# Three score slots and a ring of two PSUM banks in an attention kernel in float32

## The diff under test

PSUM is laid out anew: three score slots in banks 0 to 5, and a ring of two banks, 6 and 7. The output of a set has no bank of its own any more and takes a place in the ring. The scores of step j + 3 are issued behind the transposes of step j. The 64 matmuls of a set's output are issued together behind the first step of the next set. From step 14 on, the exponentials rotate through three buffers (the third is staging space of the queries). Projections are issued whole, in the third step of a set. The banks of the projections at the start of a batch move accordingly. Small hunks on the banks of x1, on waits of the value projection and on the end of the statistics are left out below.

```diff
@@ -466,18 +466,14 @@
     STEPS = HEADS * NT
     SETS = GROUPS * NT
     PARTS = 3
-    T_LAG = 2
-    R_LAG = HG - 1 + T_LAG
-    AV_LAG = R_LAG + 1
-    BURSTS = 2
-    BURST_STEPS = HG // BURSTS
-    O_LAG = AV_LAG + HG
-    W_LAG = O_LAG + 1
-    S_LAG = W_LAG + 3
+    SLOTS = 3
+    PROJ_AT = 2
+    STATS_IN = 6
+    T_LAG = SLOTS
+    THIRD_FROM = 14
     POOL_SHARE = 3
     ACT_ONLY = HG - 1
-    RING_BANK, RING = 4, 3
-    O_BANK = 7
+    RING_BANK, RING = 2 * SLOTS, 2
     with ExitStack() as ctx:
         q_parts = sb(ctx, "q_parts", [P, HEADS, N], F32R)
@@ -555,20 +551,29 @@
             return probsT[:, g % 2, :].rearrange("p (h k q) -> p h k q", h=HG, k=NT)
+        def slot_bank(i):
+            return 2 * (i % SLOTS)
+
         def slot(i):
-            return psum[:, 2 * (i % 2):2 * (i % 2) + 2, :].rearrange("p a n -> p (a n)")
-
-
+            return psum[:, slot_bank(i):slot_bank(i) + 2, :].rearrange("p a n -> p (a n)")
+
+        def probs_of(i):
+            if i >= THIRD_FROM and i % 3 == 2:
+                return q1_staged[:, 0, :]
+            return probs[:, i % 3 if i >= THIRD_FROM else i % 2, :]
+
+        def turned_before(i):
+            return i - 2 if i < THIRD_FROM else i - 3
         ring = []
-        for i in range(STEPS + T_LAG):
-            if i >= T_LAG:
-                ring += [("even", i - T_LAG), ("odd", i - T_LAG)]
-            if i >= R_LAG and (i - R_LAG) % HG == 0:
-                ring.append(("recip", (i - R_LAG) // HG))
-            if i >= W_LAG + HG * (SETS - NT) and (i - W_LAG) % HG == 0:
-                ring.append(("proj", (i - W_LAG) // HG - (SETS - NT)))
-        ring += [("proj", NT - 2), ("proj", NT - 1)]
+        for j in range(STEPS):
+            s, hh = divmod(j, HG)
+            ring += [("even", j), ("odd", j)]
+            if hh == 0 and s >= 1:
+                ring += [("recip", s - 1), ("o", s - 1)]
+            if hh == PROJ_AT and s >= SETS - NT + 2:
+                ring.append(("proj", s - 2 - (SETS - NT)))
+        ring += [("recip", SETS - 1), ("proj", NT - 2), ("o", SETS - 1), ("proj", NT - 1)]
         def wait_taken(engine, b, kind, i):
             s, hh = divmod(i, HG)
@@ -584,8 +589,8 @@
-        qk_banks = [ring_bank("recip", SETS - 1), O_BANK, ring_bank("proj", NT - 2), ring_bank("proj", NT - 1),
-                    RING_BANK, RING_BANK + 1, O_BANK, RING_BANK + 2]
+        qk_banks = [0, 1, 4, 5, RING_BANK, RING_BANK + 1, RING_BANK, RING_BANK + 1]
+        x1_banks = [2, 3, 4, 5]
         def taken_before(bank, f):
...
@@ -791,9 +796,12 @@
                 def exponentiate(i):
                     act.wait_ge(masked, at(b, STEPS, i + 1))
+                    if i == THIRD_FROM:
+                        for head in range(HG, HEADS):
+                            wait_placed(act, head, b + 1)
                     if i >= 2:
-                        act.wait_ge(turned, at(b, 2 * STEPS, 2 * (i - 1)))
-                    act.activation(probs[:, i % 2], slot(i), ACT.Exp, bias=far[:, i:i + 1], scale=-1.0,
+                        act.wait_ge(turned, at(b, 2 * STEPS, 2 * turned_before(i) + 2))
+                    act.activation(probs_of(i), slot(i), ACT.Exp, bias=far[:, i:i + 1], scale=-1.0,
                                    accum_out=sums[:, i // HG, i % HG:i % HG + 1]).then_inc(probs_ready, 1)
                 def take_recip(s):
@@ -803,19 +811,20 @@
                     act.activation(recipT[:, s % 2], psum[:, ring_bank("recip", s), 0:P], ACT.Copy) \
                        .then_inc(recipT_ready, 1)
-                for i in range(STEPS + T_LAG):
-                    if i >= T_LAG:
-                        take_even(i - T_LAG)
+                for i in range(STEPS + 2):
+                    if i >= 2:
+                        take_even(i - 2)
                     for f in late.get(i, ()):
                         qk_high(b, f)
-                    if i >= T_LAG and (i - T_LAG) % HG == ACT_ONLY:
-                        take_odd(i - T_LAG)
+                    if i >= 2 and (i - 2) % HG == ACT_ONLY:
+                        take_odd(i - 2)
                     if i < STEPS:
                         exponentiate(i)
-                    if i >= R_LAG and (i - R_LAG) % HG == 0:
-                        take_recip((i - R_LAG) // HG)
+                    if i >= HG + 2 and (i - 2) % HG == 0:
+                        take_recip((i - 2) // HG - 1)
                     if i >= STEPS and not last:
                         x1_high(b + 1, i - STEPS)
+                take_recip(SETS - 1)
             front(0)
             with act.Fori(0, B - 1) as b:
...
@@ -897,8 +906,8 @@
                     if s >= 1:
                         dve.wait_ge(o_lo_ready, at(b, SETS, s))
                     dve.wait_ge(av_done, at(b, SETS, s + 1))
-                    dve.tensor_tensor(o_full[:], psum[:, O_BANK, 0:P], recipT[:, s % 2], ALU.mult)
-                    dve.tensor_tensor(outputT(s // NT, s % NT)[0], psum[:, O_BANK, 0:P], recipT[:, s % 2], ALU.mult) \
+                    dve.tensor_tensor(o_full[:], psum[:, ring_bank("o", s), 0:P], recipT[:, s % 2], ALU.mult)
+                    dve.tensor_tensor(outputT(s // NT, s % NT)[0], psum[:, ring_bank("o", s), 0:P], recipT[:, s % 2], ALU.mult) \
                        .then_inc(o_ready, 1)
                 def residual(t):
@@ -908,22 +917,21 @@
                     dve.tensor_tensor(h[:, t, :], psum[:, ring_bank("proj", t), 0:D], h[:, t, :], ALU.add) \
                        .then_inc(h_ready, 1)
-                for i in range(STEPS + T_LAG):
-                    if i >= O_LAG and (i - O_LAG) % HG == 0:
-                        output((i - O_LAG) // HG)
+                for i in range(STEPS + 2):
                     if i < STEPS:
                         add_mask(i)
                     for f in late_low.get(i, ()):
                         qk_low(b, f)
-                    if i > W_LAG + HG * (SETS - NT) and (i - W_LAG - 1) % HG == 0:
-                        residual((i - W_LAG - 1) // HG - (SETS - NT))
+                    if i >= 2 * HG - 1 and i % HG == HG - 1:
+                        output(i // HG - 1)
                     if i % HG == 0 and i >= HG:
                         reciprocals(i // HG - 1)
-                    if i >= T_LAG and (i - T_LAG) % HG != ACT_ONLY:
-                        take_odd(i - T_LAG)
-                    if i >= S_LAG + HG * (SETS - NT) and (i - S_LAG) % HG == 0:
-                        statistics(b, (i - S_LAG) // HG - (SETS - NT))
-                output(SETS - 2)
+                    if i >= 2 and (i - 2) % HG != ACT_ONLY:
+                        take_odd(i - 2)
+                    if i >= HG * (SETS - NT + 2) + PROJ_AT + 2 and (i - 2) % HG == PROJ_AT:
+                        residual((i - 2) // HG - 2 - (SETS - NT))
+                    if i >= HG * (SETS - NT + 3) + 1 and (i - 1) % HG == 0:
+                        statistics(b, (i - 1) // HG - 3 - (SETS - NT))
                 if not last:
                     x1_low(b + 1, 0)
                     x1_low(b + 1, 1)
...
@@ -983,15 +991,10 @@
                 if f in (0, 2):
                     pe.wait_ge(x1T_lo_ready, at(b, XF, DC * (half + 1)))
-                if f >= 4:
+                if f >= 6:
                     pe.wait_ge(qk_lo_ready, at(b, QF, taken_before(qk_banks[f], f)))
-                elif after is not None:
-                    if f == 0:
-                        pe.wait_ge(recipT_ready, at(after, SETS, SETS))
-                    elif f == 1:
-                        pe.wait_ge(o_ready, at(after, SETS, SETS))
-                    else:
-                        pe.wait_ge(h_ready, at(after, NT, NT - 3 + f))
+                elif f == 4 and after is not None:
+                    pe.wait_ge(h_ready, at(after, NT, NT))
                 outs, cols = slice(g * P, (g + 1) * P), slice(half * BANK, (half + 1) * BANK)
                 for dc in range(DC):
                     terms = split_terms(w_hi[:, WQ + which, dc, outs], w_lo[:, WQ + which, dc, outs],
...
@@ -1034,10 +1039,12 @@
                         wait_placed(pe, head, b + 1)
                     if i < 2:
                         pe.wait_ge(v_ready, at(b, VF, 2 * i + 2))
+                    elif i == 2:
+                        pe.wait_ge(qk_lo_ready, at(b, QF, 4))
                     else:
-                        pe.wait_ge(probs_ready, at(b, STEPS, i - 1))
+                        pe.wait_ge(probs_ready, at(b, STEPS, i - SLOTS + 1))
                     for half in range(HALVES):
-                        ins = pe.matmul(psum[:, 2 * (i % 2) + half, :], q_parts[0:PARTS * HD, head, qt * P:(qt + 1) * P],
+                        ins = pe.matmul(psum[:, slot_bank(i) + half, :], q_parts[0:PARTS * HD, head, qt * P:(qt + 1) * P],
                                         k_parts[0:PARTS * HD, head, half * BANK:(half + 1) * BANK], start=True, stop=True)
                     ins.then_inc(scores_done, 1)
@@ -1051,6 +1058,8 @@
```

(69 more changed lines are left out.)

## The computation

```python
x = _layernorm(x + (adj @ x) @ W0 + b0)          # per batch, x: (1024, 256)
q = (x @ Wq + bq).reshape(b, n, 8, 32)           # k and v likewise
scores = jnp.einsum('bqhd,bkhd->bhqk', q, k) / jnp.sqrt(jnp.float32(32))
scores = scores + (1.0 - adj)[None, None, :, :] * -1000000000.0
attn = jax.nn.softmax(scores, axis=-1)
out = jnp.einsum('bhqk,bkhd->bqhd', attn, v).reshape(b, n, d)
x = _layernorm(x + out @ Wo + bo)
```

## Baseline

| | before |
|---|---|
| median of the runs | 1540.43 us |
| profiled execution, its own time | 1539.64 us |
| span of its trace | 1537.5 us |
| TensorE matmuls busy | 1465.2 us (95%) |
| TensorE weight loads busy | 1227.1 us (80%) |
| VectorE busy | 1160.6 us (75%) |
| ScalarE busy | 1096.5 us (71%) |
| GpSimd busy | 295.9 us (19%) |
| mean granted TensorE clock | 0.989 |

### One profiled run, no edit

The page is one execution under the profiler, slowest core; times in us unless marked ns, Lnnn a source line. Parts: engine busy times, 40 slices in busy tenths (PEclk is TensorE's granted clock), DMA queues, the critical chain, the costliest instruction groups (busy, mean ns, idle before and its releaser), DMA issues.

```text
span 1537.5 us, 43307 instructions
## 1 busy us (share of the span) xinstructions
PE 1465.2 (95%) x15936; PEld 1227.1 (80%) x15936; DVE 1160.6 (75%) x2420; ACT 1096.5 (71%) x2008; POOL 295.9 (19%) x429
## 2 busy tenths in 40 slices
PE   7999997999989999999899989999999999999996
PEld 6888886788878887888788868887788778887885
DVE  5544345788778887888688868886888688878886
ACT  4221211798779876998599859985998599868985
POOL 5232430121122112211220122102211211022111
PEclk9999999999999999999999999999999999999998
DMA  6112223700081007200630054004500360026000
GB/s 209 56 55 75 89 82 94 180 2 3 2 206 44 2 2 180 71 2 3 161 90 2 2 136 114 2 3 113 137 2 2 77 173 2 3 50 172 2 2 29
DMA packets 64710, 101.08 MB, mean 66 GB/s; under 512 B 7536, under 2 KB 50160, under 8 KB 64496
## 3 DMA queue, kind: packets, MB, share of 16 engines
q1 hardware_dynamic: 61040, 88.76, 21.4%
q0 software_dynamic: 3456, 9.44, 2.6%
HBM read 31.07 MB, written 16.78 MB: 31 GB/s over the span
## 4 chain that ended last, share of the span: by engine, by line
PE 72%; issue 5%; DVE 2%; ACT 2%; SPq 1%; DMA 1%; DVEq 0%; ACTq 0%; POOL 0%
PE psum L1065 26%; PE psum L1040 18%; PE psum L1086 17%; PE psum L1009 4%; PE psum L1000 4%; SPq L623 1%; PE psum L977 1%; DVE psum L874 1%; PE psum L1072 1%; DMA q_parts<-probsT 1%; DVE probsT L887 1%; ACT probs L796 1%; DMA k_parts<-probsT 0%; ACT probsT L789 0%; DVE far L874 0%
## 5 line engine op out<-in xcount | busy, mean ns | idle before, releaser
L874 DVE CUSTOM_DVE_ANT_0 psum<-psum,mask 128x1024 f32<-128x1024 f32 x512 | 628.6, 1228 | 153.6 <-PE psum L1040 103.7
L796 ACT ACTIVATE probs<-psum,far 128x1024 f32<-128x1024 f32 x512 | 573.1, 1119 | 74.2 <-DVE far L874 64.7
L1065 PE MATMUL psum<-ident,probs 128*128 128x128 f32 x4096 | 535.4, 273 | 0.5
L1065 PEld LDWEIGHTS psum<-ident,probs 128*128 128x128 f32 x4096 | 474.1, 141 | 70.4 <-ACT probsT L782 11.6
L1040 PE MATMUL psum<-k_parts,q_parts 96*128 96x512 f32 x1024 | 369.2, 442 | 35.4 <-issue 16.3
L782 ACT ACTIVATE probsT<-psum 128x512 f32<-128x512 f32 x512 | 304.4, 595 | 24.7 <-PE psum L1065 22.9
L1086 PE MATMUL psum<-probsT,v 128*32 128x128 f32 x8192 | 276.7, 276 | 2.4 <-ACT probsT L789 2.4
L887 DVE COPY probsT<-psum 128x512 f32<-128x512 f32 x384 | 260.2, 678 | 0.0
L1086 PEld LDWEIGHTS psum<-probsT,v 128*32 128x32 f32 x8192 | 208.0, 109 | 45.4 <-issue 39.8
L1040 PEld LDWEIGHTS psum<-k_parts,q_parts 96*128 96x128 f32 x1024 | 155.4, 191 | 100.3 <-issue 72.0
L703 POOL TENSOR_TENSOR recip_wide<-recip,ones 128x128 f32<-128x128 f32 x128 | 51.1, 399 | 693.0 <-DVE recip L892 693.0
(11 more groups left out here) (90 smaller groups left out, 1607.8 us busy)
## 6 DMA issues: line engine op xcount, KB each, us to landing
q_parts<-probsT SPq DMA_DIRECT2D x96, 128.0 KB, 3.1
q_parts<-q_staged SPq DMA_DIRECT2D x96, 128.0 KB, 2.8
k_parts<-x SPq DMA_DIRECT2D x96, 128.0 KB, 2.6
k_parts<-probsT POOLq DMA_DIRECT2D x72, 128.0 KB, 5.1
xin<-in_x SPq DMA_DIRECT2D x8, 1024.0 KB, 6.6
x_rows<-h SPq DMA_DIRECT2D x8, 1024.0 KB, 8.7
x<-x_rows SPq DMA_DIRECT2D x8, 1024.0 KB, 8.1
h<-x_rows SPq DMA_DIRECT2D x8, 1024.0 KB, 5.7
```

Source lines behind the costliest of these rows:

```text
L796: act.activation(probs[:, i % 2], slot(i), ACT.Exp, bias=far[:, i:i + 1], scale=-1.0, accum_out=sums[:, i // HG, i % HG:i % HG + 1]).then_ ...
L874: dve.tensor_tensor_reduce(slot(i), slot(i), mask[:, i // HG % NT, :], 1.0, FAR, ALU.add, ALU.min, far[:, i:i + 1]).then_inc(masked, 1)
L1065: ins = pe.transpose(psum[:, ring_bank(kind, i), t * P:(t + 1) * P], probs[:, i % 2, kt * P:(kt + 1) * P], ident[:])
```

## On the chip

The edit cost 14.7% of the run time.

| | before | after |
|---|---|---|
| median | 1540.43 us | 1765.38 us |
| span of the trace | 1537.5 us | 1763.6 us |
| TensorE matmuls busy | 1465.2 us (95%) | 1536.6 us (87%) |
| TensorE weight loads busy | 1227.1 us | 1205.0 us |
| mean granted TensorE clock | 0.989 | 0.985 |

The ratio is 1.147, with an interval of 1.145 to 1.149. The instructions on TensorE are as many as before (15936 matmuls), and single instructions of the other engines take as long as before; the engines wait more. From the page of the kernel after, by line and engine: busy us, mean ns of one, idle before and what ended it.

The account below looks back on a forecast made before the run. The prediction took a once-a-set loop through the two-bank ring as the bound, 9.9 us instead of 7.9: 120 sets x 2.0 = 240 us, less perhaps 10 between batches, making 1770 us, range 1640 to 1830.

Parts of the forecast that it names:

- The loop through the ring: On the two-bank ring, the reciprocals' transpose waits for ScalarE to empty the even half's bank; 9.9 us a set instead of 7.9.
- Every term of the forecast's sum: Loop from a set's second-head turn: 1.5 + 0.6 + 1.4 + 3.85 + 2.55 = 9.9 us a set.
- Three slots of scores don't shorten the loop: Score slots in PSUM: three don't shorten the 9.9 us loop, since its work is in ScalarE's and VectorE's order.
- One burst of 64 matmuls for a set's output in place of two of 32 saves 0.35 us a set: TensorE in the attention loop: one weight-shape change before and one after a burst saved, about 0.35 us a set.
- The forecast's way to a faster kernel: ScalarE empties the bank before the reciprocals; TensorE stays packed, 128 sets save 0.35 us each: 1495 us; over 2% faster, 0.06.
- The sum: Whole kernel: some 120 sets in eight batches times 2.0 us is 240 us, perhaps 10 given back, making 1770 us.
- The five with a projection: Sets with a projection should lose as much as the others, as the projection's bank is in the same small ring.
- the starts of batches: Between batches, the earlier start of scores and projections may give back 10 us in all.

## Review

### Why the prediction was right, and which steps were off

**The loop through the ring.** The change cut the ring of PSUM banks from three to two and put the set's output into it, beside the reciprocals and the turned exponentials. (A turn is the eight transposes of one head's exponentials, an even and an odd half of four each; one bank of the ring holds a half.) The forecast was that the transpose of the reciprocals waits for ScalarE's copy of an even half, that scores and burst stand behind it, and that this closes a loop of 9.9 us a set. It did, and this loop is the main cause of the measured loss. In the trace after, from turn to turn of a set's second head: 1.5 us until its odd half can be read, copy 0.6, mask to exponential 1.4, ScalarE's exponential, even, odd and exponential 1.11 + 0.47 + 0.48 + 1.09, even copy 0.66, reciprocals 0.09, scores 0.63, burst 1.88; in sum 9.9 us, where a set took 7.9 us before. Every term of the forecast's sum came within 0.1 us; the scores missed by most, 0.55 against 0.63. From the turn to the next mask the forecast went over VectorE's copy; the chain of work goes over the scores that stand behind the turn on TensorE (729.92, mask at 730.58), and the copy ends in time with them, so the sum is the same. A ring of two banks that holds the reciprocals and the output too puts copies, masks, exponentials and a burst of 64 matmuls one after the other, and that made 1765 us of 1540. Giving output and reciprocals banks of their own, with the ring still of two banks and two score slots, took the kernel from 1769.6 to 1663.2 us. Leaving out the reciprocals' transpose alone took the changed kernel from 1765.4 to 1685.1 us.

That is about half of the 225 us. The rest stayed when this loop was open, because a second one stands close behind it. With the old PSUM layout under the new order (1648.2 us), and with the banks of their own (1663.2 us), a set takes 9.03 us: TensorE's scores wait until an exponential has emptied their slot, the long burst and a turn stand behind them, and then come the next scores, mask and exponentials. The forecast had nothing of this second loop.

ScalarE works in the order of the program, and the trace shows that order: the even copy starts at 725.22, directly behind the exponential of 724.13, although the turn that it copies from had started at 723.82; where ScalarE is free, the copy of an even half starts 0.7 us behind its turn (729.17 behind 728.48). The Trainium skill says the same: PSUM — Partial Sum Buffer, in Engine vs sequencer instructions, calls the queues of ScalarE and VectorE strict FIFO, and the times above agree. The reciprocals, 128 columns wide on all 128 partitions, take a whole place in the ring, and TensorE stood idle 0.93 us for it in the set that the times above are from. The Trainium skill, on the same page, in PSUM bank collisions raise a hardware error, says that two engines at different addresses of one bank still collide where they are in the same quadrant of 32 partitions; no run here shows such a collision, as every kernel waits for a whole bank.

**Three slots of scores don't shorten the loop.** Right: with two slots in the changed kernel it took 1769.6 us against 1765.4.

**One burst of 64 matmuls for a set's output in place of two of 32 saves 0.35 us a set.** Wrong as a saving. The change of weight shape costs what was said where the burst stands behind a turn, as in the kernel before and in the one with one burst alone: 0.17 us of idle loads ahead of a burst and 0.20 behind it, and one pair of them fell away. In the changed kernel the burst stands directly behind scores, and there the loads idle 0.35 us ahead of it (726.60), so even of this small saving only half was left. The Trainium skill, TensorEngine Tiling (Array Packing), Key Properties, says that a change of the tiling mode drains TensorE; the gaps agree. But with one burst instead of two as the only edit, the kernel before took 1602.6 us, 62 more. For 1.9 us TensorE gives the others nothing new, and with two slots the scores behind the burst, their mask, their exponential and the slot that it frees form a loop of 8.77 us. The forecast's way to a faster kernel, 1495 us with the loop open, rested on this step too, and the runs speak against it: with all of the change except the PSUM layout the kernel took 1648.2 us, still 108 more than before. That kernel has two score slots; three slots with no loop through the ring at all were not run. So the forecast, which put the whole loss on the ring, had the right total and too simple a cause: the long burst costs 62 us by itself in a loop through a score slot, and in the changed kernel it is one link of 1.88 us in the loop of 9.9. The two costs don't add up: the kernel before with nothing but its ring cut from three banks to two took 1806.5 us, more than the whole change. There a set without a projection took 9.7 us, and one with a projection 11.6, where TensorE also waited 1.0 us for the projection's bank.

**The sum.** 120 sets at 2.0 us, less 10 us for the starts of batches, made 230 us, and 225 were measured, but two terms were off and cancelled, which was luck. The nine sets of a batch without a projection lost 1.96 us each (17.65 over 9), as forecast. The five with a projection lost 1.57 us each (7.86 over 5), not 2.0. And the last set with the start of the next batch took 3.0 us more (46.54 against 43.52), where the forecast's one loop of 2.0 less its share of the 10 us comes to 0.75. So the starts of batches gave nothing back. What part of the 3.0 us comes from the last set's loop and what from the start wasn't taken apart.

**Open.** One burst alone costs 62 us and the whole new order with the old banks 108; which of the other moves (the burst right behind the scores, the reciprocals' place behind the first turn of the next set, whole projections, the output's place in VectorE's order) costs the 46 us between them wasn't tried. Why the sets with a projection lost less than the others isn't shown either.

### What to carry to other kernels

When buffers are pooled, follow one turn of the ring through the program order of every engine that empties it, and add up the durations until it comes back to itself; if that sum (here 9.9 us) is above the busiest engine's work for the same stretch (here TensorE's, 7.9 us in the kernel before), the sum is the pace, and a third slot elsewhere changes nothing. Then look for the next loop, since opening the first gives back only the distance to it (here from 9.9 to 9.0 us a set). Small, rare users of a ring, such as the reciprocals and the output here, are the dangerous ones, since all that stands behind them on the producer waits as well. And a long burst on the engine that feeds the others saves its own changes of weight shape, but must be counted as a link of their loop.

### What the hardware showed that was not expected

One thing by its size: with TensorE full and VectorE and ScalarE busy 75% and 71% of the time, one burst of 1.9 us in place of two of 1.0 cost 62 us. And the idle stretches left the clock where it was: TensorE's loads stood idle for up to 1.2 us at a time in each set, its matmuls 0.93, and the mean granted clock was 0.985 in the kernel after, against 0.989 before.
